# The inputs of causal attention loaded and filled in the stage before, its first two steps projected together, and one buffer each for keys and queries

## The chip, the cores and the metric

The kernel runs on one core of a Trainium2 chip. The metric is the device time of one launch in microseconds (us), lower is better. The core has five engines with a queue each: PE (TensorE, matmuls), DVE (VectorE), ACT (ScalarE), POOL (GpSimd) and SP (SyncE, which here only issues DMAs). They meet through semaphores.

## The reference

Input `x` is 2048 tokens of width 128. Four layers follow each other, each behind a layer norm and added to its input:

```python
x = x + distance_attention(layernorm(x))   # 16 heads of 64; weights 1/(eps + distance)^2
x = x + fp4_ffn(layernorm(x))              # gate, up (128 -> 352), silu, down (352 -> 128)
x = x + causal_attention(layernorm(x))     # 16 heads of 64, rotary positions, softmax
x = x + fourier_ffn(layernorm(x))
```

The change lies in the second and third. In the second every matmul input goes through a quantisation in blocks of 16 (4-bit grid); in the third

```python
q = x @ wq.T + bq; k = x @ wk.T + bk; v = x @ wv.T + bv
q, k = q * cos + rotate(q) * sin, k * cos + rotate(k) * sin
attn = softmax(where(causal, -inf, q @ k.T) / 8)
out = (attn @ v) @ wo.T + bo
```

## The kernel before

Each layer is a block of its own: all engines meet at its end, then the next begins. Between layer two and layer three stands `layer_norm` ("ln2"), a block too.

**Feed-forward** (`fp4_feed_forward`). Twelve quantising jobs run through DVE, ACT and POOL: jobs 0 to 3 are the four blocks of 512 rows of normalised `x`, jobs 4 to 11 the eight pairs of row tiles of the hidden layer. For job n DVE does `find_peaks`, `floor`, `invert`, `normalise`; ACT does `size`; DVE then `make_offset`, `shift`, `shift_back`; POOL multiplies by the scale (line 1135). DVE interleaves job n with job n-1 in one loop, with `multiply` (silu times up, the input of job n) at the front and `add` (the output of an earlier pair into `x`) near the end. PE turns rows and projects gate, up and down. All 16 row tiles are normalised (line 1105) before the loop.

**Layer norm** (`layer_norm`). DVE takes `bn_stats` and `bn_aggr` of 16 tiles, ACT the root, DVE the reciprocal and the 16 normalised tiles (line 76), PE turns them, ACT copies them to `xnT`.

**Causal attention** (`causal_attention`). 32 steps: 8 pairs of heads times 4 blocks of 512 queries. Step t of a pair has 4, 8, 12 or 16 units (a unit: 128 keys against up to 512 queries, both heads), 320 units in all. `S g` scores unit g on PE (lines 1689, 1691), ACT exponentiates, POOL masks and sums, `A g` mixes on PE (line 1706), three units behind. Ahead of its scores a step needs "pieces", each with a place in a PE row and a PSUM bank:

- KA, KB, QA, QB (line 1594) and V (1602): projections. KA and KB are keys times cosine and sine. DVE multiplies A by the cosine (1867), B by the sine (1872), adds them (1876); ACT rounds the sum to `top` (1743 keys, 1751 queries); DVE takes `rest` = sum - top (1882); SP moves top and rest by DMA into `k_both`, `q_high` and `q_low`. `part`, `top` and `rest` are one buffer each, shared by keys and queries: so the rounding of queries waits until the keys' `top` has landed.
- X (1618): searches of the row maxima, DVE reduces each (1902, 1905). M (1625): the maxima turned, ACT copies, SP writes them into `q_low`; the scores of the step wait for that DMA.
- D and O: softmax sum and output projection.

The order on PE, ACT, DVE and SP is one list, made by a planner (`arranged`): it puts each piece before its due time, into one of 3 side banks (a piece is reckoned to hold its bank for `HELD` us) or, for X, 2 search banks. At the start it writes out all pieces of step 0, then units 0 to 2, and puts the rest in as the units go by. Before the first piece, SP loads the weights, the rotary tables (4 DMAs of 512 KB) and the mask row, and POOL fills the constant parts of `q_low` and `k_both` with six memsets (lines 1805 to 1812).

## Time and profile before

| | us |
|---|---|
| time, median of 3 runs (lowest, highest) | 2718.05 (2712.32, 2721.19) |
| profiled execution, its own time | 2718.41 |
| its span | 2716.7 |
| PE busy in the span | 2432.6 (90%) |
| DVE / ACT / POOL busy | 1840.7 / 1892.3 / 1823.3 |

The stages follow each other, so the share of the whole span hides what each is bound by. Distance attention ends at 1531.9 us, feed-forward at 1613.6, the layer norm at 1624.2; causal attention and the rest take from there to 2716.7. The profile's DVE and PE rows are read stage by stage below.

### The profile page before, as it was taken

The numbers are of one execution on the slowest core, as the hardware profiler recorded it, in microseconds if no ns is written. First come the engines' busy times: TensorE is split into PE (matmuls) and PEld (weight loads), VectorE is DVE, ScalarE is ACT, GpSimd is POOL, SyncE is SP. The second block draws the span as 40 slices with busy tenths as digits, with TensorE's granted clock in tenths as the row PEclk, the third lists the DMA queues.
The fourth block names the chain that finished last, engine by engine and source line by source line (L and its number), as shares of the span: only waits on it lengthen the run. The fifth ranks groups of instructions, "written<-read, shape, count | busy, mean of one in ns | idle before, by whom it ended". The sixth has DMA issues, their size and how long they took to land. (4 is left out here: it accounts for less than half of the span.)

```text
span 2716.7 us, 28342 instructions
## 1 busy us (share of the span) xinstructions
PE 2432.6 (90%) x9604; PEld 1161.5 (43%) x9604; DVE 1840.7 (68%) x2816; ACT 1892.3 (70%) x1259; POOL 1823.3 (67%) x933
## 2 busy tenths in 40 slices
PE   5899989999999898989897675889999999999997
PEld 3443434343434343433333252445555555555453
DVE  7777777777777777777587673666666666666552
ACT  4799999999999999999999531233433343434342
POOL 1487777777777777787888422356767576666674
PEclk8999999999999999999999786899999999999997
DMA  4221131221211312212110003322121222122200
GB/s 102 51 76 48 42 83 38 52 72 38 75 48 42 83 36 54 72 38 67 28 32 9 8 20 76 71 64 60 42 66 47 66 53 56 46 59 48 55 16 21
DMA packets 87170, 139.91 MB, mean 52 GB/s; under 512 B 15106, under 2 KB 22658, under 8 KB 87026
## 3 DMA queue, kind: packets, MB, share of 16 engines
q1 hardware_dynamic: 87026, 138.09, 20.6%
q8 instruction: 78, 1.28, 0.2%
q14 instruction: 66, 0.54, 0.1%
HBM read 34.60 MB, written 24.07 MB: 22 GB/s over the span
## 5 line engine op out<-in xcount | busy, mean ns | idle before, releaser
L655 POOL TENSOR_TENSOR da_sums<-da_sums,da_weights 128x1024 f32<-128x1024 f32 x442 | 1060.0, 2398 | 172.6 <-ACT da_weights L613 136.6
L757 DVE TENSOR_SCALAR da_weights<-da_scores 128x1024 f32<-128x1024 f32 x512 | 623.7, 1219 | 216.0 <-PE da_scores L544 213.7
L1733 ACT ACTIVATE ca_weights<-ca_scores 128x512 f32<-128x512 f32 (+3 forms) x640 | 307.4, 532 | 581.0 <-PE ca_scores L1691 569.4
L1847 POOL TENSOR_TENSOR ca_sums<-ca_sums,ca_weights 128x1024 f32<-128x1024 f32 (+3 forms) x264 | 521.1, 1974 | 110.9 <-ACT ca_weights L1733 94.2
L559 PE MATMUL da_mixed<-da_weights,da_values 128*64 128x512 f32 x2048 | 559.6, 628 | 3.8 <-ACT da_weights L613 3.7
L543 PE MATMUL da_scores<-da_q_high,da_k_both 128*128 128x512 f32 x1024 | 514.2, 502 | 12.5 <-DVE da_weights L757 6.6
L611 ACT ACTIVATE da_weights<-da_weights,da_eps 128x4096 f32<-128x4096 f32 (+2 forms) x99 | 465.6, 4703 | 0.4
L613 ACT ACTIVATE da_weights<-da_weights 128x4096 f32<-128x4096 f32 (+2 forms) x99 | 457.8, 4624 | 9.4 <-ACT da_weights L611 0.4
L604 ACT ACTIVATE da_weights<-da_weights 128x4096 f32<-128x4096 f32 (+1 forms) x97 | 450.6, 4705 | 16.1 <-DVE da_weights L757 15.7
L544 PE MATMUL da_scores<-da_q_low,da_k_both 128*128 128x512 f32 x1024 | 415.0, 405 | 0.0
L543 PEld LDWEIGHTS da_scores<-da_q_high,da_k_both 128*128 128x128 f32 x1024 | 199.1, 194 | 328.1 <-issue 250.0
L1905 DVE TENSOR_REDUCE ca_maxima<-ca_found 128x1 f32<-128x512 f32 x384 | 252.5, 686 | 92.0 <-PE ca_found L1618 89.4
L1706 PE MATMUL ca_mixed<-ca_weights,ca_values 128*64 128x512 f32 (+3 forms) x1280 | 307.7, 559 | 6.2 <-POOL ca_weights L1825 3.4
L1618 PE MATMUL ca_found<-ca_k_both,ca_q_high 128*128 128x512 f32 (+3 forms) x640 | 249.6, 452 | 25.2 <-DMA ca_q_high<-ca_top 17.8
L1689 PE MATMUL ca_scores<-ca_q_high,ca_k_both 128*128 128x512 f32 (+3 forms) x640 | 252.7, 399 | 13.4 <-DMA ca_q_low<-ca_aux 13.4
L1691 PE MATMUL ca_scores<-ca_q_low,ca_k_both 128*128 128x512 f32 (+3 forms) x640 | 233.2, 369 | 0.0
L544 PEld LDWEIGHTS da_scores<-da_q_low,da_k_both 128*128 128x128 f32 x1024 | 200.6, 196 | 61.0 <-issue 36.3
L651 POOL TENSOR_TENSOR da_sums<-da_weights 128x1024 f32<-128x1024 f32 x32 | 76.3, 2385 | 177.2 <-issue 130.0
L559 PEld LDWEIGHTS da_mixed<-da_weights,da_values 128*64 128x64 f32 x2048 | 104.9, 137 | 202.9 <-issue 197.3
L1618 PEld LDWEIGHTS ca_found<-ca_k_both,ca_q_high 128*128 128x128 f32 x640 | 116.9, 195 | 162.6 <-DVE ca_maxima L1905 66.1
L1844 POOL TENSOR_TENSOR ca_sums<-ca_weights 128x1024 f32<-128x1024 f32 x24 | 57.1, 2379 | 188.0 <-ACT ca_weights L1733 151.8
L1594 PE MATMUL ca_side<-xnT,ca_head_w 128*128 128x512 f32 x256 | 141.3, 650 | 27.4 <-DVE ca_outputs L1916 14.6
(189 smaller groups left out, 2553.1 us busy)
## 6 DMA issues: line engine op xcount, KB each, us to landing
ca_k_both<-ca_top SPq DMA_DIRECT2D x128, 128.0 KB, 2.4
ca_q_high<-ca_top SPq DMA_DIRECT2D x128, 128.0 KB, 2.4
da_q_high<-da_top SPq DMA_DIRECT2D x124, 128.0 KB
k_store<-da_top SPq DMA_DIRECT2D x112, 128.0 KB
da_k_both<-k_store SPq DMA_DIRECT2D x28, 512.0 KB
ca_k_both<-ca_rest SPq DMA_DIRECT2D x64, 128.0 KB, 2.4
ca_q_low<-ca_rest SPq DMA_DIRECT2D x64, 128.0 KB, 2.4
da_q_low<-da_rest SPq DMA_DIRECT2D x62, 128.0 KB
```

What stands on the lines that cost most here:

```text
L543: pe.matmul(out, k_both[:, half, 0, keys], q_high[:, s % 2, half, :], start=True, stop=False)
L544: last = pe.matmul(out, k_both[:, half, 1, keys], q_low[:, s % 2, half, :], start=False, stop=True)
L559: last = pe.matmul(mixed[rows, t % 2, :], values[:, p % 2, c, rows], weights[:, u % RING, half * QB:(half + 1) * QB], start=c == 0, stop=c ...
L604: act.activation(w, w, ACT.Sqrt).then_inc(rooted, root)
L611: act.activation(w, w, ACT.Ln, bias=eps[:, 0:1]).then_inc(logged, 1)
L613: act.activation(w, w, ACT.Exp, scale=-2.0).then_inc(weighed, span)
L655: pool.tensor_tensor(total, total, weights[:, u % RING, :], ALU.add).then_inc(summed, 1)
L757: dve.tensor_scalar(weights[:, g % RING, :], scores[:, g % 2, :], -2.0, 0.0, ALU.mult, ALU.max).then_inc(clipped, 1)
L1618: pe.matmul(out[:, 0:many * P], q_high[:, t % SLOTS, h, i * P:(i + 1) * P], k_both[:, p % 2, h, 0, at * P:(at + many) * P], start=True, st ...
L1706: last = pe.matmul(mixed[rows, c0:QB], values[:, p % 2, u, rows], weights[:, g % RING, h, c0:QB], start=u == 0, stop=u == 4 * j + 3)
L1733: act.activation(weights[:, g % RING, h, c0:QB], scores[:, k % BANKS, c0:QB], ACT.Exp, scale=SCALE).then_inc(weighed, 1)
L1847: pool.tensor_tensor(total, total, new, ALU.add).then_inc(summed, 1)
```

## The change

- In the feed-forward block SP also issues the loads for attention (mask row, weights of the first two head pairs, rotary tables), POOL does four of the six memsets before its first job, and ACT casts the mask row. The tiles concerned live in a structure `CausalInputs` (`given`) allocated around both blocks; attention takes them from there.
- In the same block DVE normalises four row tiles ahead of each of jobs 0 to 3, not all 16 first. From job 4 on, it finishes job n-1 (`make_offset`, `shift`, `shift_back`) before it begins job n; `add` stands behind `multiply`. At the end it takes the statistics for the next layer norm between the last `add`s; ln2 no longer takes them. PE and ACT have a few instructions in another order.
- In attention, `top` and `rest` have one place each for keys and for queries, `part` is gone (the product with the cosine stands in `rest`). A key block's top goes out in two DMAs, each to both kinds, not four. `HELD` for KB and QB is 3.0, not 4.5. The planner writes out the projections of steps 0 and 1 ahead of the searches of step 0.

DVE in the feed-forward loop, one round with an `add` (job 7 before). First before the change; names: `ff_level` the values in work, `ff_hidden` the input of the new job, `ff_downed` the output of an old one:

```order
L1040 TENSOR_TENSOR ff_hidden<-ff_silu,ff_upped 128x704 [waits ff_peaked,ff_normalised,ff_up_ready,ff_silu_ready]
L1051 TENSOR_REDUCE ff_peak<-ff_hidden 128x44 [waits ff_floored,ff_hidden_ready]
L1082 TENSOR_SCALAR ff_offset<-ff_offset 128x704 [waits ff_sized]
L1060 TENSOR_SCALAR ff_divisor<-ff_peak 128x44 [waits ff_inverted,ff_quantised,ff_peaked]
L1062 TENSOR_SCALAR ff_scale<-ff_peak 128x44
L1087 TENSOR_TENSOR ff_level<-ff_level,ff_offset 128x704 [waits ff_offset_ready]
L1070 RECIPROCAL ff_inverse<-ff_divisor 128x44 [waits ff_normalised,ff_floored]
L1092 TENSOR_TENSOR ff_level<-ff_level,ff_offset 128x704 [waits ff_shifted]
L1098 TENSOR_TENSOR x<-x,ff_downed 128x256 [waits ff_down_ready]
L1076 TENSOR_TENSOR ff_level<-ff_hidden,ff_inverse 128x704 [waits ff_quantised,ff_inverted]
```

The same round after the change:

```order
L1060 TENSOR_TENSOR ff_hidden<-ff_silu,ff_upped 128x704 [waits ff_peaked,ff_normalised,ff_up_ready,ff_silu_ready]
L1118 TENSOR_TENSOR x<-x,ff_downed 128x256 [waits ff_down_ready]
L1102 TENSOR_SCALAR ff_offset<-ff_offset 128x704 [waits ff_sized]
L1107 TENSOR_TENSOR ff_level<-ff_level,ff_offset 128x704 [waits ff_offset_ready]
L1112 TENSOR_TENSOR ff_level<-ff_level,ff_offset 128x704 [waits ff_shifted]
L1071 TENSOR_REDUCE ff_peak<-ff_hidden 128x44 [waits ff_floored,ff_hidden_ready]
L1080 TENSOR_SCALAR ff_divisor<-ff_peak 128x44 [waits ff_inverted,ff_quantised,ff_peaked]
L1082 TENSOR_SCALAR ff_scale<-ff_peak 128x44
L1090 RECIPROCAL ff_inverse<-ff_divisor 128x44 [waits ff_normalised,ff_floored]
L1096 TENSOR_TENSOR ff_level<-ff_hidden,ff_inverse 128x704 [waits ff_quantised,ff_inverted]
```

The three steps of the old job (sized, offset_ready, shifted) stood between those of the new one; now they stand together ahead of its `ff_peak`, and `x<-x,ff_downed` no longer stands between the last of them and the product into `ff_level`.

PE at the start of attention, before the change; `ca_side` are projections, `ca_found` the searches of step 0:

```order
L1594 MATMUL ca_side<-xnT,ca_head_w 128x512 [waits ca_loaded_w0]
L1594 MATMUL ca_side<-xnT,ca_head_w 128x512 x2
L1594 MATMUL ca_side<-xnT,ca_head_w 128x512 [waits ca_side_free0]
L1602 MATMUL ca_side<-ca_head_w,xnT 128x128 [waits ca_side_free1]
L1602 MATMUL ca_side<-ca_head_w,xnT 128x128 x3
L1618 MATMUL ca_found<-ca_k_both,ca_q_high 128x128 [waits ca_top_moved_q,ca_top_moved_k,ca_rest_moved_k]
L1618 MATMUL ca_found<-ca_k_both,ca_q_high 128x128
```

and after it:

```order
L1670 MATMUL ca_side<-xnT,ca_head_w 128x512 [waits ca_loaded_w0]
L1670 MATMUL ca_side<-xnT,ca_head_w 128x512 x2
L1670 MATMUL ca_side<-xnT,ca_head_w 128x512 [waits ca_side_free0]
L1678 MATMUL ca_side<-ca_head_w,xnT 128x128 [waits ca_side_free1]
L1678 MATMUL ca_side<-ca_head_w,xnT 128x128 x3
L1670 MATMUL ca_side<-xnT,ca_head_w 128x512 [waits ca_side_free2]
L1670 MATMUL ca_side<-xnT,ca_head_w 128x512 [waits ca_side_free0]
L1670 MATMUL ca_side<-xnT,ca_head_w 128x512 [waits ca_side_free1]
L1670 MATMUL ca_side<-xnT,ca_head_w 128x512 [waits ca_side_free2]
L1678 MATMUL ca_side<-ca_head_w,xnT 128x128 [waits ca_side_free0]
L1678 MATMUL ca_side<-ca_head_w,xnT 128x128 x3
L1694 MATMUL ca_found<-ca_k_both,ca_q_high 128x128 [waits ca_top_moved_q,ca_top_moved_k,ca_rest_moved_k]
```

Five projections, those of step 1, moved in front of the first search. On PE, before the change, they stood behind the scores of units 0 to 2. From unit 24 on (the first of step 3) both orders hold the same pieces behind and ahead of them.

The diff, cut to its core:

```diff
-            dve.memset(eps[:, :], LN_EPS)
-            for t in range(TILES):
-                dve.bn_stats(stats[:, t, :], x[:, t, :]).then_inc(have_stats, 1)
-            for t in range(TILES):
-                dve.wait_ge(have_stats, t + 1)
-                dve.bn_aggr(moments[:, t, :], stats[:, t, :]).then_inc(have_moments, 1)
+            dve.memset(eps[:, :], LN_EPS).then_inc(have_eps, 1)
+            if taken:
+                for t in range(TILES):
+                    dve.bn_stats(stats[:, t, :], x[:, t, :]).then_inc(have_stats, 1)
+                for t in range(TILES):
+                    dve.wait_ge(have_stats, t + 1)
+                    dve.bn_aggr(moments[:, t, :], stats[:, t, :]).then_inc(have_moments, 1)
...
+        sp.dma_start(mask_rows[:, :], masks_in).then_inc(loaded_masks, 16)
+        for p in range(2):
+            sp.dma_start(given.head_w[:, p, :], pairs_in[p]).then_inc(given.loaded_w[p], 16)
+            sp.dma_start(given.head_o[:, p, :], pairs_out[p]).then_inc(given.loaded_o[p], 16)
+        for b in range(BLOCKS):
+            cols = slice(b * QB, (b + 1) * QB)
+            sp.dma_start(given.rotary[:, :, cols], rotary_in[:, :, cols]).then_inc(given.loaded_r[b], 16)
...
+        def norm_rows(b):
+            for t in range(4 * b, 4 * b + 4):
+                dve.tensor_scalar(xn[:, t, :], x[:, t, :], moments[:, t, 0:1], rstd[:, t:t + 1],
+                                  ALU.subtract, ALU.mult).then_inc(have_rows, 1)
+
+        def take_stats(j):
+            dve.wait_ge(added, j + 1)
+            for t in range(2 * j, 2 * j + 2):
+                dve.bn_stats(stats[:, t, :], x[:, t, :]).then_inc(have_stats, 1)
+
+        def take_moments(j):
+            for t in range(2 * j, 2 * j + 2):
+                dve.wait_ge(have_stats, t + 1)
+                dve.bn_aggr(moments[:, t, :], stats[:, t, :]).then_inc(have_moments, 1)
+
         dve.memset(eps[:, :], LN_EPS).then_inc(have_eps, 1)
         dve.wait_ge(have_std, 1)
         dve.reciprocal(rstd[:, :], std[:, :]).then_inc(have_rstd, 1)
         dve.wait_ge(have_rstd, 1)
-        for t in range(TILES):
-            dve.tensor_scalar(xn[:, t, :], x[:, t, :], moments[:, t, 0:1], rstd[:, t:t + 1],
-                              ALU.subtract, ALU.mult).then_inc(have_rows, 1)
         for n in range(JOBS + 1):
-            if BLOCKS <= n < JOBS:
+            if n < BLOCKS:
+                norm_rows(n)
+                find_peaks(n)
+                if n:
+                    make_offset(n - 1)
+                floor(n)
+                if n:
+                    shift(n - 1)
+                invert(n)
+                if n:
+                    shift_back(n - 1)
+                normalise(n)
+                continue
+            if BLOCKS < n < JOBS:
                 multiply(n - BLOCKS)
+            if BLOCKS + 3 <= n < JOBS:
+                add(n - BLOCKS - 3)
+            make_offset(n - 1)
+            shift(n - 1)
+            shift_back(n - 1)
+            if n == BLOCKS:
+                multiply(0)
             if n < JOBS:
                 find_peaks(n)
-            if n >= 1:
-                make_offset(n - 1)
-            if n < JOBS:
                 floor(n)
-            if n >= 1:
-                shift(n - 1)
-            if n < JOBS:
                 invert(n)
-            if n >= 1:
-                shift_back(n - 1)
-            if BLOCKS + 3 <= n < JOBS:
-                add(n - BLOCKS - 3)
-            if n < JOBS:
                 normalise(n)
+        for j in range(PAIRS - 3):
+            take_stats(j)
+        for j in range(PAIRS - 4):
+            take_moments(j)
         for j in range(PAIRS - 3, PAIRS):
             add(j)
+            take_moments(j - 1)
+            take_stats(j)
+        take_moments(PAIRS - 1)
...
+        pool.memset(given.q_low[DH:P, :, 0, :].bitcast(F32), 0.0).then_inc(given.q_filled, 1)
+        pool.memset(given.q_low[0:DH, :, 1, :].bitcast(F32), 0.0).then_inc(given.q_filled, 1)
+        pool.wait_ge(given.q_filled, 2)
+        pool.memset(given.k_both[DH:P, 0, 0, 1, :].bitcast(F32), 1.0).then_inc(given.k_filled, 1)
+        pool.memset(given.k_both[0:DH, 0, 1, 1, :].bitcast(F32), 1.0).then_inc(given.k_filled, 1)
+        pool.wait_ge(given.k_filled, 2)
...
         size(0)
-        for c in range(BLOCKS):
-            k = WEIGHT_TURNS + c
-            if c + 1 < BLOCKS:
-                size(c + 1)
-            copy_turned(k, x_t[:, c * QB:(c + 1) * QB], turned[:, k % 2, :])
-            if c < 2:
-                swish(c)
+        size(1)
+        copy_rows(0)
+        size(2)
+        swish(0)
+        size(3)
+        copy_rows(1)
+        swish(1)
+        copy_rows(2)
+        act.wait_ge(loaded_masks, 16)
+        act.activation(given.beyond[:, :], mask_rows[:, :], ACT.Copy).then_inc(given.cast, 1)
         size(BLOCKS)
+        copy_rows(3)
         for i in range(PAIRS):
...
         turn_rows(0)
         project_gate(0)
         project_up(0)
+        project_gate(1)
         turn_rows(1)
-        project_gate(1)
         turn_rows(2)
-        turn_rows(3)
         for i in range(PAIRS + 2):
+            if i == 1:
+                turn_rows(3)
             if i + 1 < PAIRS:
...
-    TOP_MOVES, REST_MOVES, AUX_MOVES = 4, 2, 2
-
-    head_w = sb("head_w", [P, 2, CW])
-    head_o = sb("head_o", [P, 2, E])
-    rotary = sb("rotary", [P, 2, T])
-    beyond = sb("beyond", [P, 4 * P], BF16)
-    k_both = sb("k_both", [P, 2, 2, 2, T], F32R)
+    TOP_MOVES, REST_MOVES, AUX_MOVES = (2, 4), 2, 2
+    KEYS, QUERIES = 0, 1
+    FIRST_STEPS = 2
...
-    part = sb("part", [P, QB])
-    top = sb("top", [P, QB], F32R)
-    rest = sb("rest", [P, QB], F32R)
+    top = sb("top", [P, 2, QB], F32R)
+    rest = sb("rest", [P, 2, QB])
...
-    HELD = {"KB": 4.5, "QB": 4.5, "M": 0.8, "D": 4.5}
+    HELD = {"KB": 3.0, "QB": 3.0, "M": 0.8, "D": 4.5}
...
+        while rotations[0][0][1] < FIRST_STEPS:
+            put(rotations.popleft()[0])
         prepare(0)
...
-                for kind in range(2):
-                    sp.dma_start(k_both[half(h), p % 2, h, kind, cols].bitcast(F32),
-                                 top[half(h), :].bitcast(F32)).then_inc(top_moved[0], 16)
+                both = top[half(h), KEYS, :].unsqueeze(1).broadcast_to([DH, 2, QB])
+                sp.dma_start(k_both[half(h), p % 2, h, :, cols].bitcast(F32),
+                             both.bitcast(F32)).then_inc(top_moved[KEYS], 16)
             wait_used(("KB", t))
             for h in range(2):
                 sp.dma_start(k_both[half(1 - h), p % 2, h, 0, cols].bitcast(F32),
-                             rest[half(h), :].bitcast(F32)).then_inc(rest_moved[0], 16)
+                             rest[half(h), KEYS, :]).then_inc(rest_moved[KEYS], 16)
...
-        load_w(0)
-        load_rotary(0)
-        sp.dma_start(outputs[:, 1, 0:4 * P], masks_in).then_inc(loaded_masks, 16)
-        for b in range(1, BLOCKS):
-            load_rotary(b)
-        load_w(1)
-        load_o(0)
-        load_o(1)
...
-        def round_keys(t):
-            bank = bank_of(("KB", t))[0]
+        def round_part(t, kind):
+
+            name = ("KB", "QB")[kind]
+            bank = bank_of((name, t))[0]
             if t:
-                act.wait_ge(top_moved[1], 16 * TOP_MOVES * t)
-                used, n = bank_of(("QB", t - 1))
+                act.wait_ge(top_moved[kind], 16 * TOP_MOVES[kind] * t)
+                used, n = bank_of((name, t - 1))
                 act.wait_ge(side_free[used], n + 1)
-            act.wait_ge(joined, 2 * t + 1)
-            act.activation(top[:, :], side[:, bank, :], ACT.Copy).then_inc(rounded, 1)
-
-        def round_queries(t):
-            bank = bank_of(("QB", t))[0]
-            act.wait_ge(top_moved[0], 16 * TOP_MOVES * (t + 1))
-            used, n = bank_of(("KB", t))
-            act.wait_ge(side_free[used], n + 1)
-            act.wait_ge(joined, 2 * t + 2)
-            act.activation(top[:, :], side[:, bank, :], ACT.Copy).then_inc(rounded, 1)
+            act.wait_ge(joined, 2 * t + kind + 1)
+            act.activation(top[:, kind, :], side[:, bank, :], ACT.Copy).then_inc(rounded, 1)
...
-        def times_cosine(piece, at):
+        def times_cosine(piece, kind, at):
+
             t = piece[1]
             out, free = wait_side(piece)
             dve.wait_ge(loaded_r[t % BLOCKS], 16)
-            dve.scalar_tensor_tensor(part[:, :], out, bias(t, at), columns(t, 0), ALU.add, ALU.mult).then_inc(free, 1)
-
-        def add_sine(piece, cosine, at, n):
+            if t:
+                dve.wait_ge(rest_moved[kind], 16 * REST_MOVES * t)
+            dve.scalar_tensor_tensor(rest[:, kind, :], out, bias(t, at), columns(t, 0), ALU.add, ALU.mult).then_inc(free, 1)
+
+        def add_sine(piece, cosine, kind, at):
             t = piece[1]
+            n = 2 * t + kind + 1
             out, _ = wait_side(piece)
             dve.scalar_tensor_tensor(out, out, bias(t, at), columns(t, 1), ALU.add, ALU.mult).then_inc(swung, 1)
             dve.wait_ge(swung, n)
             bank, k = bank_of(cosine)
             dve.wait_ge(side_free[bank], k + 1)
-            dve.tensor_tensor(out, out, part[:, :], ALU.add).then_inc(joined, 1)
+            dve.tensor_tensor(out, out, rest[:, kind, :], ALU.add).then_inc(joined, 1)
             dve.wait_ge(joined, n)
 
-        def low_part(piece, n):
+        def low_part(piece, kind):
+            t = piece[1]
             bank = bank_of(piece)[0]
-            dve.wait_ge(rounded, n)
-            dve.tensor_tensor(rest[:, :], side[:, bank, :], top[:, :].bitcast(F32),
+            dve.wait_ge(rounded, 2 * t + kind + 1)
+            dve.tensor_tensor(rest[:, kind, :].bitcast(F32R), side[:, bank, :], top[:, kind, :].bitcast(F32),
                               ALU.subtract).then_inc(side_free[bank], 1)
...
             if kind == "KB":
-                if t:
-                    dve.wait_ge(rest_moved[1], 16 * REST_MOVES * t)
-                low_part(piece, 2 * t + 1)
+                low_part(piece, KEYS)
             elif kind == "QB":
-                dve.wait_ge(rest_moved[0], 16 * REST_MOVES * (t + 1))
-                low_part(piece, 2 * t + 2)
+                low_part(piece, QUERIES)
...
+                while not scored and len(open_pieces) > 1:
+                    end(open_pieces.popleft()[1])
```

## Rows read from the trace of the kernel before

**Rows 1.** Stretches of the span: us, busy us (instructions) by engine, clock, DMA.
```profile
1624.20:1655.70 31.50, 12.24 (x26) 5.79 (x26) 10.50 (x26) 3.36 (x5) 15.47 (x9) 0.65 0.58 155
1655.70:1692.50 36.80, 24.45 (x58) 11.59 (x58) 15.95 (x34) 4.90 (x11) 7.21 (x8) 0.64 0.19 43
1692.50:1803.90 111.40, 88.14 (x317) 43.50 (x317) 67.53 (x122) 28.15 (x58) 39.20 (x26) 0.87 0.32 75
1803.90:2650.00 846.10, 822.23 (x3630) 434.33 (x3632) 527.43 (x1094) 343.89 (x731) 565.14 (x373) 1.00 0.21 50
```

**Rows 2.** PE's waits, 1803 to 2650 us: total, times, longest.
```profile
PE ca_side L1594 <- DVE ca_outputs L1916: 11.5, 8, 1.6
...
PE ca_side L1594 <- DVE ca_rest L1882: 3.5, 6, 1.4
```

**Rows 3.** Timeline of feed-forward: start, duration, engine, line, [idle before <- releaser].
```profile
1561.34 0.89 DVE L1040 TENSOR_TENSOR ff_hidden<-ff_silu,ff_upped 128x704 f32<-128x704 f32 x1 [4.31 <-PE ff_upped L1234]
...
1571.06 0.89 DVE L1040 TENSOR_TENSOR ff_hidden<-ff_silu,ff_upped 128x704 f32<-128x704 f32 x1
...
1594.00 1.38 POOL L1135 TENSOR_TENSOR ff_hidden_q<-ff_level,ff_scale 128x704 f32<-128x704 f32 x1 [4.86 <-DVE ff_level L1092]
1594.16 1.97 DVE L1076 TENSOR_TENSOR ff_level<-ff_hidden,ff_inverse 128x704 f32<-128x704 f32 x1
...
1596.06 0.88 DVE L1040 TENSOR_TENSOR ff_hidden<-ff_silu,ff_upped 128x704 f32<-128x704 f32 x1
...
1603.61 0.89 DVE L1087 TENSOR_TENSOR ff_level<-ff_level,ff_offset 128x704 f32<-128x704 f32 x1
...
1604.54 0.89 DVE L1092 TENSOR_TENSOR ff_level<-ff_level,ff_offset 128x704 f32<-128x704 f32 x1
...
1612.89 0.42 DVE L1098 TENSOR_TENSOR x<-x,ff_downed 128x256 f32<-128x256 f32 x1 [4.49 <-PE ff_downed L1243]
```

**Rows 4.** Timeline of the layer norm behind it.
```profile
1613.60 1.28 ACT L82 ACT_TABLE_LOAD   x1 [2.85 <-PEq L2061]
...
1618.59 4.19 DVE L76 TENSOR_SCALAR ln_xn<-x,ln_moments,ln_rstd 128x128 f32<-128x128 f32 x16
```

**Rows 5.** Timeline of the attention's start.
```profile
1624.19 1.80 POOL L1805 MEMSET ca_q_low<- 64x2048 f32 x1 [17.29 <-POOLq L63]
...
1627.46 6.62 PE L1594 MATMUL ca_side<-xnT,ca_head_w 128*128 128x512 f32 x8 [4.18 <-DMA ca_head_w<-in_causal]
...
1641.45 0.60 ACT L1751 ACTIVATE ca_top<-ca_side 128x512 fp32r<-128x512 f32 x1 [8.05 <-DMA ca_k_both<-ca_top]
1642.08 2.38 SPq L1534 DMA_DIRECT2D ca_q_high<-ca_top  x4
...
1646.35 0.66 PE L1618 MATMUL ca_found<-ca_k_both,ca_q_high 128*128 128x128 f32 x2 [10.74 <-DMA ca_q_high<-ca_top]
...
1652.21 0.17 DVE L1908 TENSOR_REDUCE ca_highest<-ca_maxima 128x8 f32<-128x8 f32 x1
...
1655.75 0.80 PE L1689 MATMUL ca_scores<-ca_q_high,ca_k_both 128*128 128x512 f32 x1 [2.72 <-DMA ca_q_low<-ca_aux]
```

**Rows 6.** Timeline of its second step.
```profile
1676.92 1.19 PE L1618 MATMUL ca_found<-ca_k_both,ca_q_high 128*128 128x512 f32 x2 [6.65 <-DMA ca_q_high<-ca_top]
1677.73 1.29 DVE L1905 TENSOR_REDUCE ca_maxima<-ca_found 128x1 f32<-128x512 f32 x2 [3.88 <-PE ca_found L1618]
...
1692.51 0.80 PE L1689 MATMUL ca_scores<-ca_q_high,ca_k_both 128*128 128x512 f32 x1 [2.71 <-DMA ca_q_low<-ca_aux]
```

**Rows 7.** The first scores of the fourth step.
```profile
1803.89 0.79 PE L1689 MATMUL ca_scores<-ca_q_high,ca_k_both 128*128 128x512 f32 x1 [3.64 <-DMA ca_q_low<-ca_aux]
```

**Rows 8.** A row of searches on PE.
```profile
1730.62 2.80 PE L1618 MATMUL ca_found<-ca_k_both,ca_q_high 128*128 128x384 f32 x4 [0.19 <-DVE ca_maxima L1905]
```

**Rows 9.** PE's dense groups, 1900 to 2500 us: busy us, mean ns.
```profile
L1618 PE MATMUL ca_found<-ca_k_both,ca_q_high 128*128 128x512 f32 x282 | 118.0, 470 | 0.4 <-DMA ca_q_high<-ca_top 0.4
...
L1594 PE MATMUL ca_side<-xnT,ca_head_w 128*128 128x512 f32 x152 | 82.3, 633 | 10.7 <-DVE ca_outputs L1916 8.6 <-DVE ca_rest L1882 2.1
```

115 lines of the change are left out of this document (71 added, 44 removed).

## The prediction

> **What bounds the kernel now.** I read the stretches of the span first. From 1803.9 to 2650 us PE is busy 822.23 of 846.10 us at a granted clock of 1.00 (2.4 GHz): there attention is bound by PE, and only PE's own work or waits could move its end [rows 1]. The three stretches ahead of it are different: in the 31.5 us from its start to its first scores PE is busy 12.24, in the next 36.8 us 24.45, in the next 111.4 us 88.14, at clocks of 0.65, 0.64 and 0.87, so much of the time at the lower level of 1.2 GHz [rows 1]. These 179.7 us hold 54.9 us without a matmul. The waits of PE in the dense part come to some 15 us for projections [rows 2]. Then I read the timelines of the start. Feed-forward is a round of DVE instructions: at 1561.34 DVE has waited 4.31 us for an up projection, and behind that it never stops until the end of job 11 [rows 3]. The layer norm spends 5.0 us (1613.60 to 1618.59) before its first normalised tile [rows 4]. Attention begins at 1624.2, but its first matmul waits 4.18 us for weights, the rounding of queries 8.05 us for the keys' DMA, the first search 10.74 us for the queries' DMA [rows 5]; the scores of unit 0 start at 1655.75 [rows 5], of unit 4 (step 1) at 1692.51 [rows 6], of unit 24 (step 3) at 1803.89 [rows 7]. Every wait in this list stands on the way to the end, since nothing of step 3 can begin without what stands before it.
>
> **1. Feed-forward, 6.4 us.** (a) Before, PE turned row block 3 ahead of the second up projection, and that block left POOL late. Now the turn stands behind it, and job 3 is finished ahead of `multiply(0)`. Walking DVE, ACT and PE from 1531.9 with their durations, job 4 is done at 1556.8 as before (four tiles normalised first gain 3 us at job 0, but ACT's copies of the turned weights take 2 of them and the three tiles' groups inserted later take the rest); the second up projection is there at 1555.8, so `multiply(1)` starts at 1556.9, not 1561.34: 4.4 us. (b) The round. Two rounds without an `add` took 9.72 us (1561.34 to 1571.06), the four before 1596.06 took 25.00, 6.25 each [rows 3]. In these the product into `ff_level` takes 1.97 us, because POOL's 1.38 us job began 0.16 us before it [rows 3]; now a reduce and three small instructions stand between, 1.6 us, and the product should take the 0.88 us of an equal-sized one. Against that, more instructions follow one that they need: a pair like that starts 0.93 us apart for 0.89 us of work (1603.61 to 1604.54), an independent one overlaps (1594.16 + 1.97 is 0.07 past 1596.06): 0.11 us each [rows 3]. A round has about four more of them: 4.86 + 0.45 = 5.3 without an `add`, 6.25 - 1.09 + 0.45 = 5.6 with one. Two rounds of the first kind lose 0.9 in all, five of the second (with job 11's) gain 3.2. (c) Behind the last `shift_back` the chain to the last `add` (1612.89) is what it was, some 0.5 us shorter as the last turn no longer queues behind an output projection; then 0.8 us come on top for the last pair's statistics, the other seven pairs' lie in DVE's idle time. Sum: 4.4 - 0.9 + 3.2 + 0.5 - 0.8 = 6.4. If POOL still collided, (b) is a loss of 3.2 and the stage gains 0.9; if the round cost nothing more, it gains 9.6. I take 6.4, as all its parts but one are read from equal instructions.
>
> The four memsets (1.80 us each [rows 5]) run from 1532 to 1539.5 beside the first tiles, and POOL's first job comes at 1542: no queue. Whether a memset holds up DVE's normalised tiles no row of before shows. If each of four blocked DVE for its length, 7.2 us less the 2 us that job 0 has to wait for ACT anyway and what the later rounds absorb, it costs at most 5; I take 0, since the one collision in the rows is between two products that each read two tiles [rows 3] and a memset reads none, and keep 5 for the range. The Trainium skill (page "SBUF — State Buffer", section "SBUF: two separate sides") has a rule against this: DVE in a two-port mode and any GpSimd instruction share one port pair, and the second of them blocks in full. By it the tiles would wait if they run in such a mode, and the sum would be up to 5 us smaller; by the rows alone it stands.
>
> The loads in that block (3.2 MB, nine DMAs on SP) stand behind the layer's own three, and nobody there waits for them but ACT's cast, ten instructions later: 0. Uncovered it would be the 4.18 us that PE waits for weights today.
>
> **2. Layer norm, 3.0 us.** No statistics: what is left ahead of the first tile is the table load of 1.28 us [rows 4], the root 0.3, the reciprocal 0.25 and the gaps, 2.0 us, not 5.0. Attention then begins at 1624.2 - 9.4 = 1614.8.
>
> **3. To unit 0, 3.6 us.** The first matmul goes at once. At the slow clock four projections take 6.62 us [rows 5]. From the block's start: keys rounded at 6.0 us, queries at 9.05 us, not at 17.9 (1642.05), as they no longer wait for the keys' DMA. But five projections of step 1 now come first. Their cosine for keys waits until `rest` of step 0 is moved (10.7), that for queries until `q_low` is moved, issued behind four other DMAs (15.0); then comes what is left of the pieces: last low part 19.2, eight searches in 5.3 us as before (DVE's begin 0.6 us behind PE's 1646.35 and end at 1652.2), and 3.4 us from the maxima to the scores (1652.38 to 1655.75 [rows 5]). Unit 0 at 28.0 us, not 31.6. The new wait, on `rest`, has DVE's whole queue behind it, the searches too: so only 3.6 of the 9 us gained on the queries reach unit 0. Bounds: 0 (the queries' DMA later) to 8 (no such wait).
>
> **4. Unit 0 to unit 4, 6.3 us.** Before: 36.8 us, of which 21.2 to the first search of step 1 (1676.92), 16 searches at 0.71 us (1677.73 to 3.4 us ahead of 1692.51), and those 3.4 [rows 6]. Now the first searches run 10 us behind unit 0's scores, behind two projections of step 2; then DVE does its cosines and sines, and the other 14 searches go from 16.5 to 26.5 us, one low part between them 0.65, then 3.4: 30.5 us.
>
> **5. Unit 4 to unit 24, 8.9 us.** Before 111.4 us [rows 1]. From unit 24 on both orders hold the same. Work already done by unit 4: keys and queries of step 2, four projections of 2 x 0.54 us (82.3 / 152 [rows 9]) = 4.3. Searches in unbroken rows: 25 before (18 and 7 of steps 2 and 3), 11 after; in a row one costs (2.80 + 0.18) / 4 = 0.745 us of PE's time [rows 8], as DVE holds the two banks, between scores 0.42 (118.0 / 282 [rows 9]): 14 x 0.33 = 4.6. The 3.6 us waits for the maxima's DMA stay. Bounds: 0 (the new places of the projections wait for side banks as often as these gain) to 15.
>
> **6. From unit 24 on, 0.** Shorter holding and two buffers act in every step, but PE waits only 15 us in 846 for projections [rows 2], and they are ended by order: DVE makes a low part when the bank is asked for. I take 0; bounds -10 (`HELD` 3.0 puts claims closer) to +10.
>
> Sum: 6.4 + 3.0 + 3.6 + 6.3 + 8.9 = 28.2 us. From the profiled execution's 2718.4 (span 2716.7 and 1.7 around it; the median of the runs is 2718.05, the same within 0.02%) that is 2690.
>
> **The rivals.**
> Given back (0.17): PE is dense from 1803.9 on, and the earlier projections only fill the same three side banks sooner, so that what is won at the start turns into bank waits in units 4 to 24. For it: step 5 rests on a planner's list, and PE already waits for low parts there. Against: PE stands still or at the lower clock for a third of that stretch. Then 9.4 + 3.6 + 3 = 16 remain: 2702.
> Steady gain (0.14): with places of their own, queries are rounded up to one DMA landing earlier in all 32 steps, banks come free sooner, and most of the 15 us go: 2678. Against: POOL and ACT idle there, the order does not change much.
> Slower (0.03): HELD at 3.0 makes PE claim a bank before its low part is done in every step. Held back behind units that also feed ACT, two claims a step must cost above 0.5 us each (28.2 / 56) to eat the gain; at 0.8 us the time is 2718 - 28 + 45 = 2735. Today such waits are six in the dense part, 3.5 us in all [rows 2], so the place exists, but the price would have to grow thirteenfold.
> Not what it says (0.03): the keys' and queries' chain stays bound by landing, since SP issues both in one queue, and DVE's rounds are no shorter: only the layer norm, the 4.2 us of the weights and a little remain, 2709.
>
> **How the numbers follow.** The forecast of 2690 has 0.63; its own range is 2683 to 2698 (steps 1, 3 and 5 off by some 4 us each). 8 in 10 need the given-back case and part of the steady gain: 2681 to 2704. A change within 0.3% (8 us) can't be told from none here. Faster by more: 0.63 + 0.17 + 0.14 and 0.01 of the last case = 0.95. Within 0.3%: the other 0.02 of it. Slower: 0.03.
>
> **What would show it.** The first normalised tile of the layer norm near 1609.2; products into `ff_level` of 0.88 us, not 1.97; `multiply(1)` near 1557 with no 4 us wait; PE's first attention matmul within 0.3 us of its block; unit 0 near 1643, unit 4 near 1673, unit 24 near 1776; DVE's cosine of step 1's queries waiting for `rest`; PE idle in the dense part within 10 us of the 24 before. The prediction is wrong if unit 24 comes before 1768 or after 1786, or if the time from it to the end is not 912.8 us within 5.

## The result: 0.5% faster, half of what was forecast

The changed kernel takes 2705.98 us (median of 6 runs, 2704.28 to 2707.88), the one before 2719.64 on the same chip (6 runs, 2712.32 to 2722.69): a ratio of 0.995, 95% interval 0.9937 to 0.9963. It is faster, as forecast, but by 13.7 us and not by 28.2, and 2706 lies 2 us above the range's upper end of 2704. The profiled span went from 2716.7 to 2702.6 us.

The spans' difference of 14.1 us, cut at the same events in both traces (`unit n` is the first score matmul of unit n):

| stretch | before, us | after, us | change | forecast |
|---|---|---|---|---|
| to feed-forward | 1531.92 | 1530.68 | -1.2 | 0 |
| 1 feed-forward | 81.68 | 85.83 | **+4.2** | -6.4 |
| 2 layer norm | 10.59 | 7.55 | -3.0 | -3.0 |
| 3 attention's start to unit 0 | 31.56 | 28.80 | -2.8 | -3.6 |
| 4 unit 0 to unit 4 | 36.76 | 28.34 | -8.4 | -6.3 |
| 5 unit 4 to unit 24 | 111.38 | 98.28 | -13.1 | -8.9 |
| 6 unit 24 to the last step's first scores | 839.28 | 849.00 | **+9.7** | 0 |
| 6 from there to the end | 73.53 | 74.12 | +0.6 | 0 |

Two rows went the other way, and together they are 20.3 us off. The rest gave back 6.2 of these: 1.2 in the layer ahead, whose code is the same, and 5.0 behind feed-forward. First the stretches of the changed kernel, in the columns of [rows 1] (us; busy us of PE, weight load, DVE, ACT, POOL; clock; DMA share; GB/s):

```profile
1624.10:1652.86 28.76, 17.30 (x43) 8.47 (x43) 16.46 (x35) 3.90 (x6) 8.27 (x5) 0.68 0.47 110
1652.86:1681.20 28.34, 20.17 (x50) 9.52 (x50) 15.05 (x33) 4.90 (x11) 7.24 (x8) 0.68 0.24 56
1681.20:1779.48 98.28, 79.06 (x308) 41.22 (x309) 61.77 (x114) 27.05 (x56) 39.23 (x26) 0.90 0.29 69
1779.48:2628.48 849.00, 816.36 (x3600) 431.90 (x3601) 527.48 (x1094) 339.98 (x722) 562.26 (x371) 1.00 0.21 50
```

Compare the last row with the kernel before cut at its own two events:

```profile
1803.89:2643.17 839.28, 815.41 (x3601) 430.94 (x3601) 527.43 (x1094) 339.62 (x722) 561.59 (x370) 1.00 0.22 51
```

PE does the same work in nearly the same busy time (1.0 us more), so 8.8 of the 9.7 us are idle time: 32.6 us, not 23.9. PE's waits in that stretch say which (total, times, longest):

```profile
PE ca_side L1670 <- DVE ca_outputs L1984: 11.3, 8, 1.6
PE ca_side L1670 <- DVE ca_rest L1950: 8.0, 8, 1.6
PE ca_scores L1765 <- DMA ca_q_low<-ca_aux: 5.4, 2, 4.1
PE ca_found L1694 <- DMA ca_q_high<-ca_top: 4.2, 6, 1.5
...
PE ca_side L1701 <- DVE ca_rest L1950: 3.3, 2, 1.6
```

The first row is what it was [rows 2]; 4.1 of the 5.4 us in the third lie ahead of unit 24, outside the stretch. New are waits for low parts (`ca_rest`; 8.0 and 3.3, where L1594 had 3.5 and the other line none) and for the queries' transfer (4.2; before, 0.4). Both follow a bank of `ca_side` or a transfer that is wanted earlier than it is ready.

The start of feed-forward in the changed kernel (start, duration):

```profile
1530.68 1.80 POOL L1179 MEMSET ca_q_low<- 64x2048 f32 x1 [10.63 <-POOLq L2125]
...
1536.27 1.84 POOL L1183 MEMSET ca_k_both<- 64x2048 f32 x1
...
1532.61 3.76 DVE L1122 TENSOR_SCALAR ff_xn<-x,moments,ff_rstd 128x128 f32<-128x128 f32 x4
1536.41 0.69 DVE L1071 TENSOR_REDUCE ff_peak<-ff_xn 128x32 f32<-128x512 f32 x1
1537.13 1.02 DVE L1080 TENSOR_SCALAR ff_divisor<-ff_peak 128x32 f32<-128x32 f32 x1
```

Four normalised tiles take 3.76 us beside POOL's memsets, and an instruction on 32 elements a partition takes 1.02 us: it ends at 1538.15, when the last memset ends (1538.11). The reduce between them keeps its 0.69. In a later round, with POOL's product and no memset:

```profile
1574.43 0.88 DVE L1071 TENSOR_REDUCE ff_peak<-ff_hidden 128x44 f32<-128x704 f32 x1
1575.34 0.68 DVE L1080 TENSOR_SCALAR ff_divisor<-ff_peak 128x44 f32<-128x44 f32 x1
...
1576.61 0.89 DVE L1096 TENSOR_TENSOR ff_level<-ff_hidden,ff_inverse 128x704 f32<-128x704 f32 x1
1577.41 0.88 DVE L1060 TENSOR_TENSOR ff_hidden<-ff_silu,ff_upped 128x704 f32<-128x704 f32 x1
...
1574.59 1.39 POOL L1189 TENSOR_TENSOR ff_hidden_q<-ff_level,ff_scale 128x704 f32<-128x704 f32 x1 [4.83 <-DVE ff_level L1112]
```

The product is back at 0.89, as forecast from the 1.97 of [rows 3]. But the divisor, 0.18 us before, is now the one that stands in POOL's way: it takes 0.68 and ends at 1576.02, POOL's job at 1575.98. The collision moved; it did not go. A third one came with the tiles that moved into the loop: the last two groups of four, beside POOL's jobs on normalised `x`, take 1.85 us each, the second group, beside an idle POOL, 1.11:

```profile
1539.20 1.11 DVE L1122 TENSOR_SCALAR ff_xn<-x,moments,ff_rstd 128x128 f32<-128x128 f32 x4
...
1543.33 1.85 DVE L1122 TENSOR_SCALAR ff_xn<-x,moments,ff_rstd 128x128 f32<-128x128 f32 x4
```

The end of the stage:

```profile
1597.95 3.75 PE L1305 MATMUL ff_downed<-ff_down_t,ff_hidden_t 88*128 88x128 f32 x16 [2.18 <-ACT ff_hidden_t L1196]
...
1604.58 3.79 PE L1305 MATMUL ff_downed<-ff_down_t,ff_hidden_t 88*128 88x128 f32 x16 [1.17 <-ACT ff_hidden_t L1196]
...
1611.24 3.79 PE L1305 MATMUL ff_downed<-ff_down_t,ff_hidden_t 88*128 88x128 f32 x16 [1.17 <-ACT ff_hidden_t L1196]
```

The same sixteen matmuls take 2.05 us at a granted clock of 1.00 (2.4 GHz). From 1600 to 1620 the granted clock is 0.50 here, 1.2 GHz, and 0.65 in the kernel before, whose three took 2.05, 3.78 and 2.05. So the last `add` comes at 1615.06, 10.5 us behind the start of the last `shift_back` (1604.54); before, 8.35 behind it [rows 3]. Counted from the block's start, the 4.15 us that it lost are 1.24 up to that `shift_back`, 2.17 from there to the last `add`, and 0.74 behind it, with the last pair's statistics.

### The profile page after: what moved, and what is told of

Its sections match the earlier page's. It is cut to its first block and busy times, and to the rows that moved or that the text cites. A ratio compares the mean times of both kernels' runs of the same rounds, so it can differ in the third digit from the quotient of the medians.

```text
span 2702.6 us, 28238 instructions
## 1 busy us (share of the span) xinstructions
PE 2426.3 (90%) x9604; PEld 1162.7 (43%) x9604; DVE 1846.9 (68%) x2816; ACT 1892.2 (70%) x1259; POOL 1821.9 (67%) x933
## 5 line engine op out<-in xcount | busy, mean ns | idle before, releaser
L551 PE MATMUL da_scores<-da_q_high,da_k_both 128*128 128x512 f32 x1024 | 513.4, 501 | 12.8 <-DVE da_weights L765 7.0
L1670 PE MATMUL ca_side<-xnT,ca_head_w 128*128 128x512 f32 x256 | 139.6, 642 | 27.6 <-DVE ca_outputs L1984 12.8
```

Source lines behind the costliest of these rows:

```text
L551: pe.matmul(out, k_both[:, half, 0, keys], q_high[:, s % 2, half, :], start=True, stop=False)
```

## Experiments

Each run is compared with the kernel before on its own chip. The durations by stretch are from its profiled execution. "Block" is feed-forward's 85.83 us, "dense" the 849.00 us of the table.

### Feed-forward

**Memsets back in attention** (all else as changed):

```
 fp4_feed_forward, POOL:
-        pool.memset(given.q_low[DH:P, :, 0, :]...)   (and three more, with their waits)
 causal_attention, POOL:
+        pool.memset(q_low[DH:P, :, 0, :]...)         (the same four)
```

> The changed kernel with the four memsets of POOL back at the start of attention (six there, none in feed-forward). Port theory: a POOL instruction, a memset too, holds up DVE instructions that read one fp32 tile from SBUF (normalised tiles, the small ones of floor). Then the first four normalised tiles take 1.1 us, not 3.76, the first divisor 0.18, not 1.02; ACT's size(0) is behind its weight copies anyway, so the feed-forward block gains 0 to 2 us on the changed kernel's 85.8. Order theory: the block is slow only because instructions that need each other now stand together; tiles and block as in the changed kernel, 85.8. Attention to unit 0 unchanged at 28.8 in both, if POOL's 7.4 us of memsets end before q_low is written. Time 2704 to 2706.

Ratio 0.9936 (0.9918 to 0.9954), 2703.24 us. The block is 83.36, 2.5 us shorter; to unit 0 it is 28.09 us, so the memsets cost nothing there. DVE's first group and divisor, beside an idle POOL:

```profile
1534.16 1.12 DVE L1122 TENSOR_SCALAR ff_xn<-x,moments,ff_rstd 128x128 f32<-128x128 f32 x4
...
1536.03 0.18 DVE L1080 TENSOR_SCALAR ff_divisor<-ff_peak 128x32 f32<-128x32 f32 x1
```

3.76 and 1.02 fall to 1.12 and 0.18: shown in the trace. The early loads are no rival for it: they are in both kernels, and in the 7.5 us from the block's start the DMA share is 0.80 here and 0.83 with the memsets. `multiply(1)` starts 26.38 us behind the block's start and not 28.44, so 2.1 of the block's 2.5 us are the memsets'; the rest lies behind the last `shift_back`. The times alone are too close to prove it.

**The old order of feed-forward, with the memsets beside it:**

```
-            norm_rows(n); find_peaks(n); ...  (the change's order on DVE, ACT and PE)
+            norm_rows(0..3); then find_peaks, make_offset, floor, shift, invert,
+            shift_back, add, normalise interleaved as before
```

> The changed kernel with the feed-forward block's instruction order on DVE, ACT and PE as it was before the change (all 16 tiles first, jobs interleaved, add late); loads, memsets, mask cast and statistics stay in the block. Port theory: rounds with an add are 6.25 us again, without 4.85; the 16 tiles take about 4.2 plus 2 to 4 us beside the memsets; block 81.7 + 0.8 (statistics) + 0 to 3 = 82.5 to 85.5. Order theory: block 82.5. Either way the new order itself gains nothing: 0 to 3 us less than the changed kernel, 2703 to 2706.

Ratio 0.9954 (0.9937 to 0.997), 2708.62 us, block 89.43. The sixteen tiles take 8.21 us (4.18 before), and DVE's waits of 2.96 and 4.51 us are back with the product's 1.97. The block and the time lie above what I expected for either theory. Beside the memsets the new order is thus worth 3.6 us of block in the profiles (89.4 to 85.8), where the forecast gave the two orders 7.2 us (4.4 - 0.9 + 3.2 + 0.5). Without them it is worth far less: up to the last `shift_back` the new order takes 71.8 us in the run above, the old one 72.6 in the kernel before.

**The same with `add` behind `multiply`:**

```
             if BLOCKS <= n < JOBS:
                 multiply(n - BLOCKS)
+            if BLOCKS + 3 <= n < JOBS:
+                add(n - BLOCKS - 3)
             ...
             shift_back(n - 1)
-            if BLOCKS + 3 <= n < JOBS:
-                add(n - BLOCKS - 3)
```

> As the run before (old feed-forward order), but add stands right behind multiply, as in the change. Port theory: the product into ff_level is then on its way 0.16 us before POOL's job and holds the port, so it takes 0.88 us and POOL 1.96: rounds with an add 4.86 + 0.35 = 5.2 us, not 6.25: the block is 5 x 1.05 = 5 us shorter than in the run before, 77.5 to 80.5. If instead the length of a round comes from how many instructions follow one that they need, nothing but the add's place changes and the rounds stay 6.25. Time 2699 to 2701 by the first, 2704 by the second.

Ratio 0.9938 (0.9919 to 0.9957), 2703.74 us, block 86.35. One moved instruction takes the product out of POOL's way:

```profile
1591.08 0.88 DVE L1096 TENSOR_TENSOR ff_level<-ff_hidden,ff_inverse 128x704 f32<-128x704 f32 x1
1591.88 0.88 DVE L1060 TENSOR_TENSOR ff_hidden<-ff_silu,ff_upped 128x704 f32<-128x704 f32 x1
...
1591.24 1.96 POOL L1182 TENSOR_TENSOR ff_hidden_q<-ff_level,ff_scale 128x704 f32<-128x704 f32 x1 [3.32 <-DVE ff_level L1112]
```

In [rows 3] POOL began 0.16 us ahead of the product, and the product took 1.97. Here the product begins 0.16 us ahead of POOL, takes 0.88, and POOL takes 1.96 instead of 1.38. The one that starts second takes longer. The kernel before had this face of it too, in its last round without an `add`: the product at 1570.21 took 0.88, POOL's job at 1570.37 took 1.96. The round is 5.28 us (1586.60 to 1591.88), against 6.22 in the changed kernel and 6.25 before. Five such rounds would be worth 4.9 us; the first still takes 5.98, and up to the last `shift_back` 4.0 are won. The block is only 3.1 shorter than in the run above: 0.9 is lost behind that `shift_back`, where the last two projections run at 1.2 GHz (3.78 and 3.79 us).

### PE's clock at the end of feed-forward

**Spare matmuls**, put on the best version of that moment (memsets back, `add` behind `multiply`, HELD 4.5; its own run is told below):

```
+            if i == PAIRS - 1:
+                pe.wait_ge(hidden_ready, PAIRS)
+            if i >= PAIRS - 1:
+                stay_busy(3)      # 3 matmuls of 128 x 352 into a bank nobody reads
             if i >= 2:
                 project_down(i - 2)
             ...
+            if i >= PAIRS - 1:
+                stay_busy(3 if i <= PAIRS else 6)
 layer_norm, PE:
+                    for _ in range(16):       # spare turns ahead of the first one
+                        pe.transpose(flipped[:, 1, 0:P], identity[:, :], identity[:, :])
```

> The best version so far (HELD 4.5, memsets in attention, `add` behind `multiply` in the old order) with PE kept busy where it waits at the end of feed-forward: three spare matmuls of 128 x 352 in a bank that nobody reads, ahead of each of the last three output projections and behind each of the first two of them, six behind the last, and sixteen spare 128 x 128 turns at the start of the layer norm. Today the last two output projections take 3.78 us and the last two turns 1.92 to 1.94 at a granted clock of 0.50, against 2.05 and 1.07 at 1.00. If the clock falls because PE stands still there, they go back to 2.05 and 1.07, the block falls from 83.1 to about 78, and the time from 2696.3 to about 2690. If the clock falls whatever PE does, the spare work comes on top: three times about 1 us before each projection at the lower clock, less what lies in its waits, the block 84 to 85 and the time 2698.

Ratio 0.9914 (0.9899 to 0.9929), 2698.52 us, block 83.68: nothing won. Yet from 1600 to 1620 the granted clock was 1.00, and the output projections took 1.95 us. The theory on the clock held; the price was wrong. With 1.94 us of spare work in a wait of 1.17, a round of this end takes 6.2 us where it took 6.66, and the last `add` starts 1.8 us sooner in the block (79.9 against 81.7 in the version without). But the six spare matmuls behind the last projection run 3.72 us, past DVE's end, and the block waits for them: 3.8 us from that `add` to its end, not 1.45. So a third of it, with one behind the last projection and eight spare turns in the layer norm, with and without, on the version with HELD 6.0:

> The version with memsets in attention, `add` behind `multiply` in the old order, and HELD 6.0. By the sum of single runs: 2685.8 less what these two edits gave beside HELD 4.5 (2697.8 to 2696.3, each against its own before, 0.1 points), so about 2683.5. If feed-forward's gain of 2.6 us in the profile (85.7 to 83.1) is scatter between executions, the time stays at 2686.

> As the run beside it, with one spare matmul of 128 x 352 in each of PE's gaps at the end of feed-forward (0.65 us at 2.4 GHz, where three took 1.94) and eight spare turns in the layer norm. With three, the last output projections ran at 1.95 us and the turns at 1.04, as the filled clock theory said, but the spare work itself stood in the chain: a round of 6.22 us instead of 6.66. If one is enough to keep the clock, a round of this end takes 1.04 + 1.17 + 1.95 + 0.65, about 4.8 to 5.3 us, and the block falls by 3 to 4 us, the time to about 2680. If one is not enough, projections of 3.78 us are back and the block is that of the run beside it, within 1 us.

With one spare matmul: ratio 0.9845 (0.983 to 0.986), 2677.62 us, block 78.55. Without: 0.9874 (0.986 to 0.9889), 2685.99 us, block 83.12. The intervals touch only at their ends, and the medians of the same chip are 8.4 us apart. Of the 9.0 us between the two profiled spans 4.6 are the block, 2.8 lie in the layer ahead, whose code is the same, and 0.9 in the dense part; what unit 0 gains (1.8) is given back by unit 24. So 4.6 us are traced to the spare work, and the rest isn't. (The version without is no faster than HELD 6.0 alone, 0.9869, told below: the 2.7 us by which the two feed-forward edits shorten the block there can't be seen in the times.) Two output projections at the same place, with the spare matmul:

```profile
1600.97 2.05 PE L1292 MATMUL ff_downed<-ff_down_t,ff_hidden_t 88*128 88x128 f32 x16 [0.57 <-ACT ff_hidden_t L1186]
...
1605.66 2.05 PE L1292 MATMUL ff_downed<-ff_down_t,ff_hidden_t 88*128 88x128 f32 x16 [0.57 <-ACT ff_hidden_t L1186]
```

and without:

```profile
1604.60 3.78 PE L1289 MATMUL ff_downed<-ff_down_t,ff_hidden_t 88*128 88x128 f32 x16 [1.17 <-ACT ff_hidden_t L1183]
...
1611.26 3.78 PE L1289 MATMUL ff_downed<-ff_down_t,ff_hidden_t 88*128 88x128 f32 x16 [1.17 <-ACT ff_hidden_t L1183]
```

They follow each other by 4.69 us instead of 6.66.

### The dense part

**HELD 4.5 in the changed kernel:**

```
-    HELD = {"KB": 3.0, "QB": 3.0, "M": 0.8, "D": 4.5}
+    HELD = {"KB": 4.5, "QB": 4.5, "M": 0.8, "D": 4.5}
```

> The changed kernel with HELD for KB and QB at 4.5 as before. Planner theory: the 9.7 us that the changed kernel loses from unit 24 to the first unit of the last step (849.0, not 839.3) come from claims of a side bank that the planner puts closer with 3.0; with 4.5 the stretch is 839 to 842 and the time 2696 to 2699. Transfer theory: they come from the keys' tops in one transfer of 256 KB (3.8 us to landing, not 2.4) and from PE's and DVE's waits for it: 849 and 2706.

Ratio 0.9918 (0.9896 to 0.994), 2697.84 us, dense 839.85: what was lost is back, by one number. PE's waits for the low parts and the queries' transfer there:

```profile
PE ca_side L1670 <- DVE ca_rest L1950: 3.2, 5, 1.4
...
PE ca_found L1694 <- DMA ca_q_high<-ca_top: 0.4, 2, 0.2
```

**The rival: the longer transfer.** The keys' `top` goes in transfers of 256 KB that land after 3.8 us, where 128 KB landed after 2.4.

```
-                both = top[half(h), KEYS, :].unsqueeze(1).broadcast_to([DH, 2, QB])
-                sp.dma_start(k_both[half(h), p % 2, h, :, cols]..., both...)
+                for kind in range(2):
+                    sp.dma_start(k_both[half(h), p % 2, h, kind, cols]..., top[half(h), KEYS, :]...)
```

> The changed kernel with HELD still 3.0, but the keys' top sent as four transfers of one part each again, not as two that repeat their source. Both theories start from the same row: in the dense part a `top` transfer of 256 KB lands 3.8 us after its issue, one of 128 KB before landed after 2.4. If the longer landing is what makes PE wait in the dense part (theory transfers), its wait for `ca_q_high` (4.2 us) goes and the stretch from unit 24 to the last step's first scores falls from 849.0 to about 843, the time to about 2700. If the planner's HELD is the cause (as undoing it alone gave 839.9 back), the stretch stays at 849 within 1 us and the time within 2 us of the changed kernel's 2706; the stretch from attention's start to unit 0 may change by 1 us either way, as SP issues two more transfers ahead of the queries' there.

Ratio 0.9941 (0.9926 to 0.9955), 2705.89 us, dense 849.39. The queries' waits fall from 4.2 to 2.0 us, those for low parts stay at 8.0 and 3.3, and the stretch does not move. PE's idle time does fall, by 1.5 us (32.6 to 31.2), but the granted clock goes to 0.50 twice, for 3.4 us each, right behind a wait of 1.6 us, and PE is busy 1.8 us longer. So the longer transfer makes at most some 2 of the 9.7 us; as the cause of them the rival falls.

**HELD 3.0 in the kernel before:**

```
-    HELD = {"KB": 4.5, "QB": 4.5, "M": 0.8, "D": 4.5}
+    HELD = {"KB": 3.0, "QB": 3.0, "M": 0.8, "D": 4.5}
```

> The kernel before with one number changed: HELD of the low parts 3.0, not 4.5. If a claim of a side bank ahead of its low part costs PE by itself (theory planner), the dense stretch grows by about 9.7 us from 839.3 and the time goes to about 2729, clearly slower. If HELD 3.0 is harmful only together with the new order of the transfers (`rest` in one tile, keys ahead of queries), the dense stretch grows by less than 3 us and the time stays within 4 us of before. What 3.0 does for units 4 to 24 is seen here alone as well: the changed kernel won 13.1 us there, with HELD 4.5 in it 12.7.

Ratio 1.0021 (1.0011 to 1.0031), 2725.49 us; dense 846.98, 7.7 more than before. The waits of the changed kernel are there without any of its other edits:

```profile
PE ca_side L1594 <- DVE ca_rest L1882: 8.4, 9, 1.6
...
PE ca_found L1618 <- DMA ca_q_high<-ca_top: 3.6, 6, 1.4
PE ca_side L1625 <- DVE ca_rest L1882: 3.4, 2, 1.7
```

The whole time grows by 4.6 us and not by the 9.7 I had put there, since 3.0 wins elsewhere: units 0 to 24 take 142.5 us, not 148.1. This run also shows how far one execution's block may be trusted: its feed-forward is the code of before, and it took 84.09 us, not 81.68. Its last three output projections all ran at 3.78 to 3.79, so the end's clock alone can make some 2.4 us.

**More holding, in the changed kernel and in the one before** (the same line with 6.0, and 7.5):

> The changed kernel with HELD 6.0 for the low parts. With 3.0 the dense stretch took 849.0 us, with 4.5 839.9. If PE's claim comes too early as long as HELD is below what DVE and the queue really need, 6.0 takes a little more off: 836 to 839.5, and the time is 2694 to 2697. If 4.5 already covers it and more holding only puts other pieces off, the stretch stays at 840 or grows and the time is 2698 to 2702. Either way the units 4 to 24 (98.6 us at 4.5, 98.3 at 3.0) show what the start pays for it.

> The kernel before with HELD 6.0, not 4.5. In the changed kernel 3.0, 4.5 and 6.0 gave dense stretches of 849.0, 839.9 and 832.9 us; in the kernel before 3.0 and 4.5 gave 847.0 and 839.3. If the holding time acts through the planner alone and has nothing to do with the other edits (theory), 6.0 gives about 833 here too and a time of 2712 to 2716, ratio about 0.997. If it needs the places of their own for keys' and queries' parts (rival), the stretch stays at 837 or more and the time at 2718 or above.

> The changed kernel with HELD 7.5. PE's waits for the low parts and for the queries' transfer in the dense stretch came to 16.4 us at 3.0 (ca_rest 12.2, q_high 4.2), 5.8 at 4.5, 2.0 at 6.0. If these waits are the whole of it, little is left: 7.5 gives 831 to 833 and a time within 3 us of 2686. If the planner goes on gaining by fewer bank conflicts, the stretch falls below 829; if held banks now put off what the next step needs, it grows to 835 or more.

| HELD | before: dense, us | changed: dense, us | changed: ratio (95%) |
|---|---|---|---|
| 3.0 | 846.98 | 849.00 | 0.995 (0.9937 to 0.9963) |
| 4.5 | 839.28 | 839.85 | 0.9918 (0.9896 to 0.994) |
| 6.0 | 832.65 | 832.88 | 0.9869 (0.9852 to 0.9885) |
| 7.5 | not run | 845.38 | 0.9925 (0.991 to 0.994) |

The two columns are the same within some 2 us: the holding time acts by itself, through the planner. With 6.0 the kernel before takes 2707.66 us, ratio 0.9953 (0.9937 to 0.997): one number gives what the whole change gave. That is 12 us off, against the 4 to 8 that I expected: 6.6 in the dense part and 4.8 ahead of it, from attention's start to unit 24 (174.9 us, not 179.7). At 6.0 PE's waits for low parts in the changed kernel are nearly gone (0.9, 0.8 and 0.6 us), and 8.3 us of `ca_outputs` are left:

```profile
PE ca_side L1670 <- DVE ca_outputs L1984: 8.3, 6, 1.6
```

At 7.5 another wait has grown, that for the maxima's transfer at a step's first scores (inside the stretch 1.4 us in all at 6.0):

```profile
PE ca_scores L1765 <- DMA ca_q_low<-ca_aux: 8.1, 4, 3.9
```

Of the three outcomes that I had written down, the two short ones did not come; the third did, further than its 835. The two stretches, at 6.0 and at 7.5:

```profile
1776.90:2609.80 832.90, 814.80 (x3600) 430.39 (x3600) 526.05 (x1094) 339.35 (x722) 562.65 (x371) 1.00 0.21 51
```

```profile
1778.77:2624.15 845.38, 823.09 (x3601) 432.12 (x3601) 524.88 (x1094) 339.78 (x722) 562.66 (x371) 0.99 0.21 50
```

Of the 12.5 us, 4.2 are idle time (18.1 to 22.3), and by 8.3 PE is busy longer. The granted clock is 1.00 at 6.0 all the way but for the first 3.3 us. At 7.5 it goes to 0.50 three times more, for 13.7 us in all, each time in or just behind a wait of 2.1 to 3.9 us: two of these are waits for the maxima, one is for `ca_outputs`. Half of the 13.7 us, 6.8, is an estimate of what that costs; the other 1.5 us of busy time stay open.

This run also repeats the changed kernel's feed-forward code. Its block takes 83.68 us and not 85.83: up to the last `shift_back` it is the same (73.85 and 73.86), but the last output projections take 2.44, 3.78 and 2.05 us, nearly as in the kernel before, and the last `add` comes 8.37 us behind, where it was 10.5.

### Attention's start

**Loads back at attention's start** (weights and rotary tables; the masks stay):

```
 fp4_feed_forward, SP:
-            sp.dma_start(given.head_w[:, p, :], pairs_in[p])...   (w, o and rotary)
 causal_attention, SP:
+        load_w(0); rotary x 4; load_w(1); load_o(0); load_o(1)
```

> The changed kernel with the weights and the rotary tables loaded at attention's start again, as before; all else as changed. Prediction's step 3 gave the early loads 4.2 us (PE's wait for weights before its first projection). By that, the stretch to unit 0 grows from 28.8 to about 32.5 to 33, feed-forward's block stays within 1 us of 85.8, and the time goes to about 2710. The rival is that the landing of the loads in feed-forward slows that block (DMA share 0.96 in its first 8 us, and DVE's first tiles take twice their time there): then the block falls by 2 us or more with the loads gone and the time stays at 2706 to 2708.

Ratio 0.9963 (0.9948 to 0.9978), 2712.14 us; this interval overlaps the changed kernel's (0.9937 to 0.9963), so the price is read from the profile. To unit 0 it is 33.36 us, 4.6 more, and the block stays (85.66). The wait is that of [rows 5]:

```profile
1628.59 6.34 PE L1671 MATMUL ca_side<-xnT,ca_head_w 128*128 128x512 f32 x8 [4.09 <-DMA ca_head_w<-in_causal]
```

**One, two or three steps projected ahead** (`FIRST_STEPS` 1 and 3):

> The changed kernel with FIRST_STEPS 1: only step 0's projections stand ahead of its searches, those of step 1 go behind them as before. If the second step's early projections are what shortened unit 0 to unit 4 (36.8 to 28.3), that stretch goes back to about 36 and the stretch to unit 0 falls from 28.8 to about 25.5, since the searches no longer stand behind five projections and the cosine that waits for `rest`: in sum some 4 us slower, about 2710. The rival is that the order of the start is only a shift: what one stretch loses the other gains, and the sum from attention's start to unit 24 (155.4 us) stays within 1 us.

> The changed kernel with FIRST_STEPS 3: the projections of three steps ahead of the first scores. One step instead of two put unit 0 5.1 us earlier and unit 24 7.7 us later than two. If the start is short of projected steps behind unit 0 (theory), three steps put unit 0 some 5 us later, and the stretch from it to unit 24 gains 5 to 10 more: time 2700 to 2706. If two steps already feed PE until unit 24 (rival), the 5 us are lost: 2711.

| FIRST_STEPS | to unit 0 | 0 to 4 | 4 to 24 | sum | time, ratio (95%) |
|---|---|---|---|---|---|
| 1 | 23.69 | 35.91 | 108.63 | 168.2 | 2718.17, 0.999 (0.998 to 0.9999) |
| 2 (the change) | 28.80 | 28.34 | 98.28 | 155.4 | 2705.98, 0.995 (0.9937 to 0.9963) |
| 3 | 37.11 | 29.00 | 90.78 | 156.9 | 2709.44, 0.9952 (0.9936 to 0.9969) |

With one step, unit 0 comes 5.1 us sooner and unit 24 12.8 us later: three times the 4 us that I expected in sum, and nearly the whole gain of the change. (The 7.7 us in the expectation for three steps takes the 5.1 off twice; the run gave 12.8.) With three, unit 0 comes 8.3 us later, not 5, the way from it to unit 24 is 6.8 shorter, unit 24 is 1.5 us later than with two, and the ratio is the same: between the theory and its rival.

### The version that beats both

HELD 4.5, memsets back, `add` behind `multiply` in the old order:

> The changed kernel with three parts of it undone or mended: HELD 4.5; the four memsets back at attention's start; and feed-forward's order as before but with `add` behind `multiply`, so that POOL's job meets neither the product nor the divisor. From the single runs: dense stretch 840 (HELD alone gave that), feed-forward block 86.35 - 2.5 to 4 = 82.4 to 83.9 if the memsets cost there what they cost the changed kernel, 4 if DVE's sixteen normalised tiles fall from 8.2 to the 4.2 us of before and all of it reaches the end. Time about 2697.8 - 2.5 = 2695 by the first, 2693 by the second. If the tail of the block at 1.2 GHz takes the gain away (rival), the block stays at 85 to 86 and the time at 2698.

Ratio 0.9907 (0.9893 to 0.9922), 2696.34 us; dense 840.50, block 83.13, sixteen tiles 4.19. Against the same order with the memsets in the block (86.35), the tiles' 4.0 us are back and all of them reach the last `shift_back` (69.2 us from the block's start, not 73.3), but 0.9 is lost behind it, where DVE waits for projections at 1.2 GHz: the block is 3.2 shorter. The interval overlaps that of HELD 4.5 alone (0.9918), so the times do not part these two. With HELD 6.0 and the spare matmul above this becomes the fastest kernel here, 2677.62 us, 1.55% below before.

## Why the prediction was wrong

Of the two signs that I had set, the second fired: from unit 24 to the end it takes 923.1 us, not 912.8 within 5. Unit 24 comes at 1779.5, inside 1768 to 1786, and that is in part luck: feed-forward's 10.6 us too many met 1.2 too few in the layer ahead and 6.3 too few in steps 4 and 5.

**Step 6, from unit 24 on: wrong, 9.7 us.** "Shorter holding and two buffers act in every step, but PE waits only 15 us in 846 for projections": the buffers did nothing there (839.85 against 839.28 with equal HELD), the holding did all of it. The argument took the waits of before as a ceiling for what the edit could do. They were a ceiling for a gain and none for a loss: the waits were that short because 4.5 held them so. I had written the bound down, +10, and the mechanism too, as the slower rival, and then asked of it a price of 0.5 us for each of 56 claims before it would matter. It cost 9.7 / 56 = 0.17 us a claim, far too little for that rival's time of 2735 and enough to take a third of the gain. A rival that is too weak to turn the sign still belongs in the sum.

**Step 1, feed-forward: wrong, 10.6 us.** All its terms but the statistics' 0.8 failed; 7.9 us of the miss lie ahead of the last `shift_back` (6.7 forecast as a gain, 1.2 lost), 2.6 behind.
- The memsets, taken as 0. I reasoned that a memset reads nothing, and so can't collide. It does: 3.76 us instead of 1.12 for four tiles, 8.21 instead of 4.18 for the sixteen in the old order, and `multiply(1)` 2.1 us later in the new. The rule that I had set against the rows, from the Trainium skill's page "SBUF — State Buffer", section "SBUF: two separate sides", speaks of any GpSimd instruction and of the loser blocking in full; the trace agrees with it twice over, by the memsets and by the pair that changed places when their starts did (1.97 and 1.38, 0.88 and 1.96).
- (b), the round: 6.04 without an `add` and 6.22 with one, not 5.3 and 5.6. The product did fall by 1.09. Of 6.25 - 1.09 = 5.16 to 6.22 the divisor makes 0.50 (0.68 against 0.18), and 0.56 is left for instructions that now follow one they need, where I gave 0.45. The 0.50 was missing: I checked only the instruction that had collided, not what would stand in POOL's 1.39 us now.
- (a), `multiply(1)` at 28.4 us from the block's start, against 29.4 before and 25 forecast: the first jobs, and with them everything behind, came 2.1 us later by the memsets (26.4 without them). For the other 1.4 us the rows offer the two groups of tiles that took 1.85 us beside POOL's jobs and not 1.11, also without the memsets; no run took these apart.
- (c), the end: 2.2 us longer and not 0.5 shorter, with the projections at 1.2 GHz. The code of before took 2.05 or 3.78 us there from one execution to another, and 2.4 us more for its block; the code of the change, with the clock nearly as in the kernel before, took 8.37 us for this chain against 8.35 before (the run with HELD 7.5). So the 2.2 us are the clock's, and the 0.5 that I had put down as a gain did not come.

**Step 2, layer norm: right,** 3.04 us against 3.0.

**Step 3, to unit 0: right in its parts,** 2.8 against 3.6. PE's first projection goes at once, and the loads are worth 4.6 us when undone, 4.2 forecast. The new wait is where I put it:

```profile
1636.04 0.75 DVE L1933 SCALAR_TENSOR_TENSOR ca_rest<-ca_side,ca_head_w,ca_rotary 128x512 f32<-128x512 f32 x1 [2.52 <-DMA ca_k_both<-ca_rest]
...
1639.26 0.75 DVE L1933 SCALAR_TENSOR_TENSOR ca_rest<-ca_side,ca_head_w,ca_rotary 128x512 f32<-128x512 f32 x1 [1.07 <-DMA ca_q_low<-ca_rest]
```

The stretch also depends on how far the low clock of feed-forward's end reaches: the first eight matmuls of attention take 5.97 us here and 3.67 in the runs with HELD 4.5 and 7.5, whose unit 0 comes at 26.6 us; by unit 24 that is given back (155.4, 155.2 and 154.7 us). The keys' cosine of step 1 waits for `rest` until 12.0 us from the block's start (10.7 forecast), that of the queries until 15.2 (15.0).

**Step 4, unit 0 to 4: right and too small,** 8.4 against 6.3.

**Step 5, unit 4 to 24: the mechanism right, the size too small,** 13.1 against 8.9. It was priced by pieces that move; undoing the second step's early projections costs 12.8 us from attention's start to unit 24 where I expected about 4, so its worth lies mostly in these stretches. PE's clock there rose from 0.87 to 0.90, and with three steps ahead they get shorter still. How the 4.2 us divide between clock, order and places was not measured. HELD is no plain term of them: 3.0 instead of 4.5 took 3.8 us off these units in the kernel before and 0.3 in the changed one (98.6 against 98.3).

By its gain of 16 us the given-back rival (2702) comes nearest to the 13.7 measured, by the time alone the 2709 of the last rival; neither has the reason. The banks of units 4 to 24 did not take the gain; the planner's number did, in the part I had called untouched, and with it the memsets and the divisor in feed-forward.

## What to carry to other kernels

Where a change touches a constant of a planner, run that constant alone at both sides of its value, on the old kernel too, before pricing anything else: here one number was worth as much as the whole change. At an unchanged clock the idle time of the bounding engine bounds what an edit of its waits can win, and says nothing of what it can lose. When an instruction is moved out of another engine's way, list what then stands there, and count a memset as much as a product.

## What was not expected of the hardware

- DVE's tensor-scalar instructions, down to 128 x 32, stretch until POOL's instruction ends, a memset included: 0.18 us became 1.02 and 0.68. A reduce (0.88, 0.69) beside the same POOL instruction kept its time.
- Of a pair that collides, the one that starts 0.16 us later waits: DVE's product 1.97 and POOL's 1.38, or 0.88 and 1.96.
- PE's output projections take 2.05 us at a granted clock of 1.00 and 3.78 at 0.50. With waits of 1.17 us between pieces of 2 us the clock fell, with one spare matmul (0.76 us in the trace) in each it stayed at 1.00 from 1595 to 1610, and the block was 4.6 us shorter.
- In the dense part, where PE is busy 96 to 97% of the time in both, waits of 1.6 to 3.9 us were followed by 3.4 to 6.8 us at a granted clock of 0.50 in two runs (four transfers for the keys, HELD 7.5); waits of 1.6 us in the changed kernel were not.
